# Global attention: row maxima taken in one 1024-column and four 512-column units a period, with four PSUM banks split as one double slot and two single ones

### What is the reference?

```python
# layer 0, global half: 6 heads of 32, 9216 queries, 2304 pooled keys; twice (batch of 2)
q = (x.reshape(Bx, N, C) @ Wl_q).reshape(Bx, N, L_HEADS, HEAD_DIM).transpose(0, 2, 1, 3)
...
attn = jnp.einsum('bhnd,bhmd->bhnm', q, k) * SCALE
attn = jax.nn.softmax(attn, axis=-1)      # over the 2304 keys
out = jnp.einsum('bhnm,bhmd->bhnd', attn, v)
...
return out @ Wl_proj + bl_proj
# around it: x + conv(groupnorm(x)), twice; the second layer is a displaced 5x5 depthwise convolution
```

### What does the change do?

Both kernels compute the same maxima with the same matmuls and use four PSUM banks. Afterwards a period of five units goes with each pair, in place of three units of 1024 columns: units 0, 1, 3 and 4 have 512 columns (one matmul, or two of 256) and alternate between banks 2 and 3, unit 2 has 1024 columns and owns banks 0 and 1. So a unit waits for the read of the unit two, two, five, three or three earlier. Unit 0 goes after score 0, units 1 and 2 after score 2, unit 3 after score 4, unit 4 after score 5. A tile has 45 units (9 wide, 36 narrow) in place of 27. Ahead of the first tile 55 units are computed, in place of 32; afterwards three pairs take a second period. A query row has four or five partial maxima in place of three (each row has five places, set to -3e38 once).

```diff
--- before.py
+++ after.py
@@ -805,25 +805,28 @@
     UNITS = KB * PER_KB
     PAIRS = KB // 2
     PER_PAIR = 2 * PER_KB
-    SCORE_BANKS, MAX_SLOTS = 3, 2
+    SCORE_BANKS, MAX_BANKS = 3, 4
     RING = 14
     SLOTS = 4
     SCALE = float(D) ** -0.5
     STEP = 64.0
 
-    WIDE = 2 * BANK
-    FULL = KEYS // WIDE
-    REST = KEYS - FULL * WIDE
-    REST_QB = WIDE // REST
-    GROUP = REST_QB * FULL + 1
-    MAXU = QB // REST_QB * GROUP
-    assert REST * REST_QB == WIDE
-    MAX_PAIR = MAXU // PAIRS
-    MAX_FIRST = MAXU + 5
+    PIECES = KEYS // BANK
+    REST = KEYS - PIECES * BANK
+    assert REST * 2 == BANK
+    PIECES_2 = 2 * PIECES + 1
+    PATTERN = [[(0, 0, 1), (0, 1, 1), (0, 2, 2), (1, 0, 1), (1, 1, 1)],
+               [(1, 2, 1), (1, 3, 1), (2, 0, 2), (2, 2, 1), "rest"],
+               [(2, 3, 1), (3, 0, 1), (3, 1, 2), (3, 3, 1), "rest"]]
+    PERIOD = 5
+    WIDE_AT = 2
+    QB_PATTERN = 4
+    MAXU = QB // QB_PATTERN * PERIOD * len(PATTERN)
+    MAX_FIRST = MAXU + 2 * PERIOD
     CATCH_UP = 3
-    MAX_AHEAD = MAX_FIRST + PAIRS
-    assert PAIRS % CATCH_UP == 0
-    assert MAX_PAIR * PAIRS == MAXU
+    MAX_AHEAD = MAX_FIRST + 3 * PERIOD
+    assert MAXU == PERIOD * PAIRS
+    MAX_AT = {0: 1, 2: 2, 4: 1, 5: 1}
 
 
     PV_LAG = 2
@@ -849,7 +852,7 @@
         ones = sb("ones32", [LANES, D])
         probs = sb("probs", [LANES, RING, QT])
         prob_sum = sb("prob_sum", [LANES, 2, QT])
-        part_max = sb("part_max", [LANES, QB, FULL + 1])
+        part_max = sb("part_max", [LANES, QB, PIECES + 1])
         tile_max = sb("tile_max", [LANES, 32])
         max_rows = sb("max_rows", [LANES, 32])
         max_split = sb("max_split", [LANES, 2, 32], f16)
@@ -860,14 +863,14 @@
         recip = sb("recip", [LANES, QUARTER])
         o_norm = sb("o_norm", [LANES, QUARTER])
         score_ps = ctx.enter_context(nc.psum_tensor("score_ps", [LANES, SCORE_BANKS, BANK], f32))
-        max_ps = ctx.enter_context(nc.psum_tensor("max_ps", [LANES, MAX_SLOTS, WIDE], f32))
+        max_ps = ctx.enter_context(nc.psum_tensor("max_ps", [LANES, MAX_BANKS, BANK], f32))
         out_ps = ctx.enter_context(nc.psum_tensor("out_ps", [LANES, BANK], f32))
 
         q_in, kv_in, m_in, m_saved = sem("q_in"), sem("kv_in"), sem("m_in"), sem("m_saved")
         consts_set, filled, drained, pv_done = sem("consts_set"), sem("score_filled"), sem("score_drained"), sem("pv_done")
         paired = [sem(f"paired{i}") for i in range(3)]
         adds_done, out_moved, spread_done = sem("adds_done"), sem("out_moved"), sem("spread_done")
-        inv_step, early_in = sem("inv_step"), sem("early_in")
+        inv_step, early_in, part_set = sem("inv_step"), sem("early_in"), sem("part_set")
         maxqk_done, max_read, m_ready = sem("maxqk_done"), sem("max_read"), sem("m_ready")
         o_ready, o_saved, dve_step = sem("o_ready"), sem("o_saved"), sem("dve_step")
         block = ctx.enter_context(nc.Block())
@@ -893,14 +896,28 @@
 
             return (PAIRS - 1) * t + max(pair, 1)
 
+        def max_unit_of(g):
+
+            n = g % MAXU // PERIOD
+            return n // len(PATTERN) * QB_PATTERN, n % len(PATTERN), PATTERN[n % len(PATTERN)][g % PERIOD]
+
+        def max_place(g):
+
+            i = g % PERIOD
+            return (0, 2) if i == WIDE_AT else (2 + (i - (i > WIDE_AT)) % 2, 1)
+
+        def max_freed(g):
+
+            i = g % PERIOD
+            back = (2, 2, PERIOD, 3, 3)[i]
+            return g - back + 1
+
         def max_units(t, pair):
 
-            done = MAX_PAIR * (PAIRS * t + pair)
-            extra = [min(PAIRS, max(0, (PAIRS * t + p + CATCH_UP - 1) // CATCH_UP)) for p in (pair, pair + 1)]
-            if t < CATCH_UP:
-                return range(MAX_FIRST + done + extra[0], MAX_FIRST + done + MAX_PAIR + extra[1])
-            g = done + MAX_AHEAD
-            return range(min(g, MAXU * TILES), min(g + MAX_PAIR, MAXU * TILES))
+            n = PAIRS * t + pair
+            extra = [min(3, (m + 8) // 9) for m in (n, n + 1)]
+            first = MAX_FIRST + PERIOD * (n + extra[0])
+            return range(min(first, MAXU * TILES), min(first + PERIOD * (1 + extra[1] - extra[0]), MAXU * TILES))
 
         def slot(t, kb):
             return probs[:, (KB * t + kb) % RING, :]
@@ -975,21 +992,24 @@
         @block.tensor
         def _(pe):
             def max_unit(g):
-                t, j = g // MAXU, g % MAXU
-                if j == 0:
+                t = g // MAXU
+                if g % MAXU == 0:
 
                     pe.wait_ge(q_in, 48 * (t + 1))
                     pe.wait_ge(kv_in, 64 * (t // CHUNKS + 1))
-                if g >= MAX_SLOTS:
-
-                    pe.wait_ge(max_read, g - MAX_SLOTS + 1)
-                first_qb, r = j // GROUP * REST_QB, j % GROUP
-                if r < REST_QB * FULL:
-                    parts = [(first_qb + r // FULL, r % FULL * WIDE + i * BANK, i * BANK, BANK) for i in range(2)]
+                if max_freed(g) > 0:
+
+                    pe.wait_ge(max_read, max_freed(g))
+                first_qb, which, piece = max_unit_of(g)
+                bank, banks = max_place(g)
+                if piece == "rest":
+                    qb = first_qb + 2 * which - 2
+                    parts = [(qb + i, PIECES * BANK, bank, i * REST, REST) for i in range(2)]
                 else:
-                    parts = [(first_qb + i, FULL * WIDE, i * REST, REST) for i in range(REST_QB)]
-                for qb, key, to, n in parts:
-                    last = nc.tensor.matmul(max_ps[:, g % MAX_SLOTS, to:to + n], q_ring[0:3 * D, t % SLOTS, qb * LANES:(qb + 1) * LANES],
+                    qb, at, count = piece
+                    parts = [(first_qb + qb, (at + i) * BANK, bank + i, 0, BANK) for i in range(count)]
+                for qb, key, b, to, n in parts:
+                    last = nc.tensor.matmul(max_ps[:, b, to:to + n], q_ring[0:3 * D, t % SLOTS, qb * LANES:(qb + 1) * LANES],
                                             k_ring[0:3 * D, t // CHUNKS % 2, key:key + n], start=True, stop=True)
                 last.then_inc(maxqk_done, 1)
 
@@ -1037,6 +1057,7 @@
                 for t in range(TILES):
                     for pair in range(PAIRS):
                         due = list(max_units(t, pair))
+                        doubled = len(due) > PERIOD
                         if pair >= PV_LAG:
                             weigh(t, pair - PV_LAG)
                         elif t > 0:
@@ -1045,8 +1066,9 @@
                             fold(t - 1)
                         for i in range(PER_PAIR):
                             scores(t, PER_PAIR * pair + i)
-                            if i in (0, 2, 4, 5) and due:
-                                max_unit(due.pop(0))
+                            for _ in range(MAX_AT.get(i, 0) + (doubled and i < PERIOD)):
+                                if due:
+                                    max_unit(due.pop(0))
                 for pair in range(PAIRS - PV_LAG, PAIRS):
                     weigh(TILES - 1, pair)
                 fold(TILES - 1)
@@ -1167,17 +1189,18 @@
                 nc.vector.transpose(recip[:, :], recip_t[:, :, :].rearrange("p a b -> p (a b)")).then_inc(inv_step, 1)
 
             def read_unit(g):
-                j = g % MAXU
                 dve.wait_ge(maxqk_done, g + 1)
-                if j == 0:
+                if g % MAXU == 0:
 
                     dve.wait_ge(dve_step, SMALL * (g // MAXU) + 1)
-                first_qb, r = j // GROUP * REST_QB, j % GROUP
-                if r < REST_QB * FULL:
-                    qb = first_qb + r // FULL
-                    out, src = part_max[:, qb, r % FULL:r % FULL + 1], max_ps[:, g % MAX_SLOTS, :]
+                first_qb, which, piece = max_unit_of(g)
+                bank, banks = max_place(g)
+                if piece == "rest":
+                    qb = first_qb + 2 * which - 2
+                    out, src = part_max[:, qb:qb + 2, PIECES], max_ps[:, bank, :].rearrange("p (c k) -> p c k", k=REST)
                 else:
-                    out, src = part_max[:, first_qb:first_qb + REST_QB, FULL], max_ps[:, g % MAX_SLOTS, :].rearrange("p (c k) -> p c k", k=REST)
+                    qb, at, count = piece
+                    out, src = part_max[:, first_qb + qb, at:at + 1], max_ps[:, bank:bank + banks, :].rearrange("p b k -> p (b k)")
                 nc.vector.tensor_reduce(out, src, AX.X, ALU.max).then_inc(max_read, 1)
 
             def split_max(t):
@@ -1198,7 +1221,9 @@
             with dve.If(roles["vector"] == LOW):
                 nc.vector.memset(k_ring[3 * D:3 * D + 2, 0, :], STEP).then_inc(consts_set, 1)
                 nc.vector.memset(ones[:, :], 1.0).then_inc(consts_set, 1)
+                nc.vector.memset(part_max[:, :, :], -3.0e38).then_inc(part_set, 1)
                 nc.vector.memset(tile_max[:, :], 0.0).then_inc(dve_step, 1)
+                dve.wait_ge(part_set, 1)
                 for g in range(MAX_FIRST):
```

### What does the profiler show before the change?

How to read it: one execution, slowest core, us unless ns; L and a number is a source line. 1 busy time by engine, 2 the same in 40 slices (tenths; PEclk the granted TensorE clock), 3 DMA queues, 4 the chain that set the end, 5 groups by cost and what they waited for, 6 DMA issues and landing times. The chain is left out here.

```text
span 1844.1 us, 27816 instructions; the slowest of 8 cores (577.9 to 1844.1 us)
## 1 busy us (share of the span) xinstructions
PE 1641.7 (89%) x10762; PEld 623.9 (34%) x10762; DVE 1443.4 (78%) x1546; ACT 1177.7 (64%) x2196; POOL 1396.5 (76%) x678
## 2 busy tenths in 40 slices
PE   0287689999999999999999999999999999998467
PEld 0154413333333333333333333333333333332147
DVE  7777587888888888888888888888888888881184
ACT  1244306677777777777777777777777777767452
POOL 3244205889898999989999989999998999889530
PEclk9999859999999999999999999999999999999878
DMA  9654307899999999999999999999999999999587
GB/s 295 211 156 152 100 20 148 169 182 193 193 191 199 197 191 193 192 195 198 196 187 194 197 201 195 191 185 192 205 197 193 189 191 187 203 195 197 114 236 154
DMA packets 110309, 339.94 MB, mean 184 GB/s; under 512 B 48602, under 2 KB 55546, under 8 KB 108922
## 3 DMA queue, kind: packets, MB, share of 16 engines
q0 software_dynamic: 46224, 252.47, 70.3%
q1 hardware_dynamic: 63722, 84.74, 15.9%
q10 hardware_dynamic: 224, 0.88, 0.1%
HBM read 59.72 MB, written 25.88 MB: 46 GB/s over the span
## 5 line engine op out<-in xcount | busy, mean ns | idle before, releaser
L1181 DVE TENSOR_REDUCE part_max<-max_ps 128x1 f32<-128x1024 f32 (+1 forms) x972 | 1132.8, 1217 | 228.9 <-PE max_ps L992 225.9
L1065 ACT ACTIVATE probs<-score_ps 128x512 f32<-128x512 f32 x1944 | 1027.4, 607 | 383.0 <-PE score_ps L1005 298.4
L1122 POOL TENSOR_TENSOR prob_sum<-prob_sum,probs 128x1536 f32<-128x1536 f32 x249 | 979.7, 3934 | 5.0 <-DMA probs<-probs 4.6
L1005 PE MATMUL score_ps<-q_ring,k_ring 98*128 98x512 f16 x1944 | 639.8, 382 | 14.1 <-DMA q_ring<-maxima 6.2
L992 PE MATMUL max_ps<-k_ring,q_ring 96*128 96x512 f16 (+1 forms) x2160 | 599.6, 368 | 25.6 <-DMA q_ring<-q_parts 10.4
L1107 POOL DMA_DIRECT2D probs<-probs x321 | 376.3, 1177 | 179.1 <-PE out_ps L1016 154.5
L1016 PE MATMUL out_ps<-probs,v_ring 128*32 128x384 f32 x5184 | 486.3, 493 | 8.1 <-ACT out_sb L1072 8.1
L1005 PEld LDWEIGHTS score_ps<-q_ring,k_ring 98*128 98x128 f16 x1944 | 187.0, 97 | 460.2 <-ACT probs L1065 268.7
L992 PEld LDWEIGHTS max_ps<-k_ring,q_ring 96*128 96x128 f16 x2160 | 183.7, 98 | 266.0 <-DVE part_max L1181 137.4
L1016 PEld LDWEIGHTS out_ps<-probs,v_ring 128*32 128x32 f32 x5184 | 138.3, 109 | 267.8 <-issue 140.5
L1122 POOL TENSOR_TENSOR prob_sum<-probs 128x1536 f32<-128x1536 f32 x36 | 132.2, 3672 | 22.0 <-issue 22.0
(11 more groups left out here) (138 smaller groups left out, 766.9 us busy)
## 6 DMA issues: line engine op xcount, KB each, us to landing
probs<-probs POOLq DMA_DIRECT2D x321, 768.0 KB, 7.8
pieces<-x SPq DMA_DIRECT2D x9, 1536.0 KB, 20.8
x_ring<-x SPq DMA_DIRECT2D x18, 768.0 KB, 7.3
q_ring<-q_parts SPq DMA_DIRECT2D x108, 96.0 KB, 6.3
q_parts<-q_st SPq DMA_DIRECT2D x24, 288.0 KB, 3.1
attention_out<-o_norm SPq DMA_DIRECT2D x36, 192.0 KB
att_late<-attention_out SPq DMA_DIRECT2D x4, 1152.0 KB, 19.3
xb<-x_mine SPq DMA_DIRECT2D x6, 576.0 KB, 21.5
```

Source lines behind the costliest of these rows:

```text
L1005: nc.tensor.matmul(score_ps[:, n % SCORE_BANKS, :], k_ring[0:3 * D + 2, t // CHUNKS % 2, kb * LANES:(kb + 1) * LANES], q_ring[0:3 * D + 2, ...
L1065: nc.scalar.activation(probs[:, kb % RING, at:at + BANK], score_ps[:, n % SCORE_BANKS, :], ACT.Exp, scale=SCALE).then_inc(drained, 1)
L1122: nc.gpsimd.tensor_tensor(whole, first, slot(t, 2 * pair), ALU.add).then_inc(adds_done, 1)
L1181: nc.vector.tensor_reduce(out, src, AX.X, ALU.max).then_inc(max_read, 1)
```

### What were the times without the change?

| | |
|---|---|
| time, median of 3 (lowest to highest) | 1852.31 us (1845.68 to 1853.72) |
| the profiled execution | 1845.93 us |
| its span, slowest core | 1844.1 us |
| TensorE / VectorE / ScalarE / GpSimd busy | 89% / 78% / 64% / 76% |
| maximum reads (L1181) | 972, 1132.8 us busy, mean 1217 ns |
| idle of VectorE before them | 228.9 us, 225.9 of it ended by TensorE (L992) |
| maximum matmuls (L992) | 2160, 599.6 us busy |
| exponentials (L1065) | 1944, 1027.4 us busy, 383.0 us idle before |
| GpSimd adds (L1122) | 249, 979.7 us busy, mean 3934 ns |
| joining DMAs (L1107) | 321, 768 KB each, 7.8 us from issue to landing |

### What was expected?

The prediction took a close-run loop and no single engine as the bound. Of 33 to 65 us from the vanished wait it counted about 32, less 4 for reads ahead of the first tile: 28 us gain, 1824 us, range 1788 to 1862.

### What happened to the run time?

The kernel now needs 0.83% more time.

The changed kernel takes 1864.57 us (median of 20 runs), the kernel before 1845.74 us in the same comparison (20 runs): a ratio of 1.0083, 95% interval 1.0064 to 1.0101. Some executions of either kernel have one die at a lower granted clock and take some 50 us more; medians here are over all runs, ratios over the others alone (their means: 1863.7 and 1848.3 us). The change is slower, where a gain of 28 us was forecast. The profiled execution took 1865.27 us; its slowest core spans 1863.5 us.

A forecast was written before the change was run, and what follows sets the result against it.

The forecast's parts named there:

- TensorE's wait for the slots in every pair: In each pair of key blocks, TensorE's wait for VectorE's maxima reads should go: 33 to 65 us over the stage.
- A read of 512 columns takes 685 ns, and VectorE stays below the pair: VectorE's five reads a pair take 3.96 us, against 3.65; with other work it stands near 4.15 of 4.41 us.
- The reads ahead of the first tile cost 4 us more: Before the first tile, reads grow from 32 to 55, from 38.9 to 43.5 us: plus 4 us.
- VectorE's other work is 17 us in 400: VectorE's work besides the unit reads, 17 us in 400, was added to its reads, giving about 4.15 us a pair.
- DMA and GpSimd would cap the gain, 28 us: DMA leaves 3% and GpSimd 8% in the stage, so only about 32 us gain was taken, less 4: 28 us.
- The strongest way to the other side: Reads of 0.75 us or more make VectorE the bound; stage 1 to 2% longer, 1875 us; chance of slower 0.19.

### Why was the prediction wrong?

The prediction gave 1824 us and a range of 1788 to 1862; measured was 1864.57 us, 0.83% slower (interval 0.64 to 1.01%) than the kernel before, which took 1845.74 us in this comparison. The step that failed is the one that took VectorE's small instructions at a fixed duration wherever the change puts them.

**The main cause.** Once a tile VectorE multiplies the tile's maxima into fp16, 128x32 elements. The change moved this instruction from 2.6 us into the fifth pair of key blocks to 0.7 us into it, and there GpSimd is in the midst of a 4 us add. VectorE's multiply does not end before the add does: its median went from 181 to 1623 ns, and 29 of the 32 long ones end within 0.05 us after an add. In the one early tile in which it took only 0.26 us at the same place in the pair, that pair took 4.84 us and not the median 6.21, on all four cores. (In one later tile it took 0.18 us, because the add came late; there TensorE waited for that add, and the pair took 5.62 us.) VectorE meanwhile reads no maxima unit, the narrow PSUM banks do not come free, TensorE stands, and the fifth pair grew from 4.98 to 6.61 us on average. With only the multiply and the remainder moved three units later, the changed kernel took 1812.62 us, a ratio of 0.9808 (0.9784 to 0.9832) to the kernel before: about 50 us less than the change as made. That run shows the cause outright. The Trainium skill, "SBUF — State Buffer", section "Who interferes with whom", says that VectorE and GpSimd share one pair of SBUF ports, that `tensor_scalar` can take a mode that needs it, that an instruction with two SBUF inputs needs its read side against a GpSimd instruction that reads, and that whoever is first keeps it for the whole instruction. By that rule the multiply and the remainder can be held, and the reduces can't. The traces agree: the multiply took up to 4.06 us and the remainder up to 4.20, while the reduce ahead of them took 0.22 us inside an add. The transpose between them was not held either, 0.21 us. That the ports are what holds them was not tried by itself; that the hold goes with the running add, and that it costs the time, the runs show.

**TensorE's wait for the slots in every pair should go (0.1 to 0.2 us a pair).** Right. The ordinary pair fell from 4.33 to 4.14 us, the 90 waits of 0.32 us in 400 us are gone, and it shows as gain as soon as the multiply is out of the way.

**A read of 512 columns takes 685 ns, and VectorE stays below the pair.** Right: 684 ns, and VectorE still stands idle 0.47 us (median) between the last read of an ordinary pair and the first of the next.

**The reads ahead of the first tile cost 4 us more.** About right, and a little low: from the first of them to the last they took 43.9 us and not 38.6, on every core. The first score came only 1.6 us later on core 4 (273.0 and not 271.4 us), in part because the reads began 1.6 us earlier in that execution; in four later runs with the narrow units it came at 272.8 to 275.8 us.

**VectorE's other work is 17 us in 400.** This is the step that failed. I took this sum of durations, which holds the four small instructions of a tile, as fixed and asked only whether it fits in. The multiply's duration depended on what GpSimd did at that moment, and the change moved that moment. The kernel before had it in the trace too: its last multiplies took 1.86 and 3.12 us where the adds lay otherwise. The multiply and the remainder together went from 20.3 to 72.1 us over the span of one core. These 52 us are near the 47 between the forecast gain of 28 us and the measured loss of 19, but not their exact account: about 0.4 us of each break are free, and with some of the longest ones TensorE's clock fell on top.

**DMA and GpSimd would cap the gain, 28 us.** Not tested by the change as made. With the late multiply the gain was 1.9%, 35 us, and the DMA engines were then busy 1.00 of 800 to 1200 us in place of 0.97, and in 16 of 36 tiles the multiply was held again. Holds under 1 us cost at most 0.03 us there. The rest of what its fifth pairs lose, about 6 us in 31 tiles, lies in seven tiles where TensorE begins the fold of the exponentials' sum 0.05 us after a late add of GpSimd, idle for up to 2.23 us before it. That is the same add that holds the multiply, so the two prices aren't told apart. So the cap is real and near, and my 28 us for the mechanism alone was of the right size.

**The strongest way to the other side** was a narrow read of 0.75 us or more, which makes VectorE the bound. The time did end on the other side, but not by that way: VectorE's reads were as fast as forecast, and it was stopped, not full.

**The first three tiles** were not in the forecast, but for the reads ahead of them; they lost 9.4 us on core 4 (139.0 to 139.2 us and not 142.5 on the other three cores). They hold a remainder of 4.03 us and a multiply of 4.06 us, and TensorE's granted clock was 0.50 for 13.6 us of them, 3.4 in the kernel before. That the pairs with a second period of units are the reason was tried, by spreading these units one by one, and it gained nothing (1866.10 us, and 143.9 us in the three tiles). With the multiply late and these pairs left as they are, the three tiles took 134.3 and 135.7 us in two runs in place of 142.5 (133.1 in the kernel before).

How dear a stop is was measured apart: with four plain reduces in the old place of the multiply, and the multiply late, the kernel took 1834.29 us. VectorE's break in reading was 1.69 us and the fifth pair 5.60 us; without them 0.47 and 4.78 us; in the changed kernel 2.30 and 6.21 us. So about the first 0.4 us of more break are free, and the rest is paid one for one.

It isn't the narrow slots alone either. The kernel before, with one unit more ahead of the first tile so that its maxima too end with the fourth pair, took 1873.12 us, a ratio of 1.0129 (1.0097 to 1.0161), and 1855.55 us with the multiply two units later; what was left over the kernel before lay in its first three tiles, with two remainders of 4.2 us. Where a tile lost more than the hold itself, TensorE's clock had fallen too. With the unit more ahead three fifth pairs took 8.4, 9.6 and 8.7 us, 1.6 to 1.8 us over what their multiplies explain, and in the changed kernel three took 9.04, 11.13 and 9.28 us, 1.5 to 2.4 us over it (estimates, from the one-for-one price above). In all six TensorE had stood idle for 1.80 to 3.61 us waiting for VectorE, and about its restart the granted clock fell to 0.50 (1.2 GHz) for 3.4 us, in one of them for 6.8. Idle times of 1.96 and 2.44 us in two other tiles were not followed by a fall, and these tiles lost no more than the hold. That the clock is the whole of the rest was not tried by itself. Open is what the kernel with the late multiply would take if GpSimd's adds were never late.

### What carries over to other kernels?

When a change moves the place of a unit boundary, look at what hangs on it: list the small instructions that go with the boundary and ask what each other engine runs at their new moment. A tiny VectorE instruction of the held kinds, put inside a long GpSimd one, costs the rest of that one. A group whose maximum is more than ten times its median, as this multiply's already was before the change (181 and 3124 ns), is the sign to look for; the cure was to move two instructions by three units, for which no engine waited.

### What was not expected of the hardware?

- A `tensor_scalar` of 128x32, fp32 to fp16, took 181 ns alone and up to 4062 ns beside a GpSimd add of 128x1536; 29 of 32 long ones ended within 0.05 us after an add. A `scalar_tensor_tensor` of the same size took 192 ns and up to 4198 ns. A `tensor_reduce` of 60 columns and a transpose, inside the same add, kept 0.22 and 0.21 us.
- In the case shown at 346.46 us the held remainder's recorded start lies 0.42 us ahead of the add's recorded start (346.88), though both end together. Which of the two really began first the trace does not say.
- GpSimd's adds took longer where one of its own DMA issues was recorded across their start. In 400 to 1600 us of the kernel before, 13 adds with an issue running only at their end took 3.44 us (median), 57 with one running only at their start 3.76 us, and 169 with one at both ends 4.05 us.
- After an idle time of 2.23 us TensorE's granted clock was 0.50 for 3.4 us, and the fifth pair was about 1.7 us longer than the break alone explains (an estimate: 9.04 us, less 7.3 by the one-for-one price of a break of 3.44 us).
